# Routed experts: eight stretches of blocks, one per weight slot, conditional weight loads, and the 48-row remainders of two blocks in two row halves

**Profiler page.** The page is one execution under the profiler, slowest core; times in us unless marked ns, Lnnn a source line. Parts: engine busy times, 40 slices in busy tenths (PEclk is TensorE's granted clock), DMA queues, the critical chain, the costliest instruction groups (busy, mean ns, idle before and its releaser), DMA issues. The chain is left out here.

```text
span 1854.6 us, 34622 instructions
## 1 busy us (share of the span) xinstructions
PE 1505.8 (81%) x11492; PEld 1001.0 (54%) x11492; DVE 1305.0 (70%) x2912; ACT 862.6 (47%) x1383; POOL 327.4 (18%) x594
## 2 busy tenths in 40 slices
PE   4577999998665888888788878886999499999990
PEld 2233367776553455555455545555655377777770
DVE  7889677556585999999899989995461133333336
ACT  5300211110155899989899988991211122222220
POOL 0000000000144311111011101110037433333330
PEclk9698999998877899999899989998799799999995
DMA  3110298000235999999999999993122499999987
GB/s 113 70 67 0 63 307 20 1 1 1 72 81 128 156 181 178 183 188 180 167 166 189 185 156 184 176 175 48 43 74 98 139 295 298 296 299 299 297 262 235
DMA packets 564558, 281.49 MB, mean 152 GB/s; under 512 B 469457, under 2 KB 540002, under 8 KB 563266
## 3 DMA queue, kind: packets, MB, share of 16 engines
q1 hardware_dynamic: 553138, 252.92, 64.1%
q0 software_dynamic: 8976, 24.65, 3.5%
q10 hardware_dynamic: 2304, 2.10, 0.3%
HBM read 120.48 MB, written 58.32 MB: 96 GB/s over the span
## 5 line engine op out<-in xcount | busy, mean ns | idle before, releaser
L1097 DVE TENSOR_SCALAR_CACHE_REDUCE c_scores<-c_psS,c_sq 128x1024 f32<-128x1024 f32 x256 | 313.5, 1278 | 35.7 <-PE c_psS L929 35.6
L1097 DVE TENSOR_SCALAR_CACHE_REDUCE ctxT<-c_psS,c_sq 128x1024 f32<-128x1024 f32 x256 | 314.1, 1279 | 6.0 <-PE c_psS L929 4.6
L929 PE MATMUL c_psS<-c_kh,c_qh 48*128 48x512 bf16 x1024 | 202.8, 399 | 119.4 <-DVE c_scores L1097 54.2
L1065 ACT ACTIVATE c_counts<-c_scores,c_row 128x2048 int16<-128x2048 f32 x128 | 255.5, 1996 | 27.8 <-DMA c_countsD<-c_counts 16.4
L1065 ACT ACTIVATE c_counts<-ctxT,c_row 128x2048 int16<-128x2048 f32 x128 | 255.4, 1996 | 15.1 <-DMA c_countsD<-c_counts 12.1
L954 PE MATMUL c_psO<-c_countsD,c_vh 128*32 128x128 f16 x3072 | 217.1, 221 | 0.0
L1653 DVE TENSOR_TENSOR d_b_hidden<-d_b_gate,d_psH 128x128 f32<-128x128 f32 x123 | 35.5, 289 | 237.0 <-ACT d_b_gate L1632 237.0
L954 PEld LDWEIGHTS c_psO<-c_countsD,c_vh 128*32 128x32 f16 x3072 | 186.1, 98 | 0.0
L1589 PE MATMUL d_psH<-d_colsT,d_wide 128*128 128x128 f32 x1476 | 185.2, 276 | 0.0
L1589 PEld LDWEIGHTS d_psH<-d_colsT,d_wide 128*128 128x128 f32 x1476 | 173.1, 188 | 0.7 <-ACT d_colsT L1624 0.4
L989 POOL TENSOR_SCALAR c_row<-c_row 128x1 f32<-128x1 f32 x256 | 73.4, 287 | 565.5 <-DVE c_scores L1097 293.1
(11 more groups left out here) (237 smaller groups left out, 2232.4 us busy)
## 6 DMA issues: line engine op xcount, KB each, us to landing
d_wide<-in_wide_d SPq DMA_DIRECT2D x123, 496.0 KB, 3.8
d_rows_in<-sorted_x SPq DMA_DIRECT2D x123, 130.0 KB, 4.4
sorted_x<-zeros SPq DMA_DIRECT2D x1, 15744.0 KB, 59.6
ctxT<-sorted_y SPq DMA_DIRECT2D x16, 512.0 KB, 5.2
c_qh<-c_qT SPq DMA_DIRECT2D x16, 384.0 KB, 5.0
d_rest<-in_rest_d SPq DMA_DIRECT2D x123, 48.0 KB, 3.7
c_qT<-c_staged SPq DMA_DIRECT2D x16, 256.0 KB, 2.9
c_kT<-c_staged SPq DMA_DIRECT2D x16, 256.0 KB, 3.2
```

Of the source, the lines that this page charges most:

```text
L929: nc.tensor.matmul(psS[:, half, r * BLK:(r + 1) * BLK], qh[rows, q, u, i * P:(i + 1) * P], kh[rows, q, u, half * BLK:(half + 1) * BLK], st ...
L1065: nc.scalar.activation(counts[:, j % RING, :], score_row(j), ACT.Exp, bias=row[:, j % RING, 2:3], scale=-1.0, accum_out=sums[:, q, place:p ...
L1097: nc.vector.tensor_scalar(score_row(j)[:, half * HALFW:(half + 1) * HALFW], psS[:, half, :], sq[:, q, 1, i, u:u + 1], None, ALU.mult, ALU. ...
```

**Timings so far.**

- median of 3 runs: 1845.4 us (1841.91 to 1850.15)
- profiled execution: its time / span in the trace: 1856.33 us / 1854.6 us
- block loop, first transpose to last load of rows: 1468.8 to 1800.3 us
- window 1500 to 1700 us: PE busy, granted clock: 100%, 1.00
- same window: DMA busy share, rate: 0.95, 297 GB/s
- same window: SyncE (SPq) waits at L1317 for the sent rows of its slot: 31.6 us in 57 waits
- start of PE L1597 in two neighbouring blocks: 1601.08 and 1603.84 us
- starts of SPq L1319, where its line waits least: 1516.43, 1518.66 and 1520.89 us

**Reference program.**

```python
def _L1_ffn_ref(hidden_states, gate_w, shared_gate_w, w13, w2, se_gate_up_w, se_down_w):
    TOP_K = 4                              # E = 60 experts, I = 176, H = 256
    x = hidden_states.reshape(-1, H)
    gu = x @ se_gate_up_w.T
    shared = jax.nn.silu(gu[:, :I_sh]) * gu[:, I_sh:] @ se_down_w.T
    shared = shared * jax.nn.sigmoid(x @ shared_gate_w.T)
    probs = jax.nn.softmax((x @ gate_w.T).astype(jnp.float32), axis=-1)
    weights, sel = jax.lax.top_k(probs, TOP_K)
    cw = jnp.zeros((M, E), jnp.float32).at[jnp.arange(M)[:, None], sel].add(weights)

    def step(acc, ews):
        w13_e, w2_e, cw_e = ews
        gu_e = x @ w13_e.T
        h = jax.nn.silu(gu_e[:, :I]) * gu_e[:, I:]
        return (acc + cw_e[:, None] * (h @ w2_e.T), None)
    sparse, _ = jax.lax.scan(step, jnp.zeros((M, H), jnp.float32), (w13, w2, cw.T))
    return (shared + sparse).reshape(orig_shape)
```

**Change tried.** Each weight slot x now gets a contiguous stretch of blocks: 15 each (FULL), and one more for the first three (REMAIN). The loop still takes one block of each slot in turn, so a slot sees the blocks of its stretch one after another. SyncE reads two numbers per block, the expert and whether the block is the first of its expert; the two weight loads carry that second number as a condition and move nothing where it is 0 (the first block of each stretch is always loaded). The 48-row weights and hidden rows of odd slots lie in partitions 64 to 111. The 48-row down matmuls are held back and issued for two blocks, one behind the other, after every second block; the copies out of PSUM then also come two at a time. VectorE computes the new number with three more operations.

```diff
+    FULL = BLOCKS // SLOTS
+    REMAIN = BLOCKS - FULL * SLOTS
...
-    rest = sb("d_rest", [REST, SLOTS, DIM])
+    rest = sb("d_rest", [64 + REST, SLOTS // 2, DIM])
...
-    def load_weights(sp, n, x):
-        expert = sp.value_load(block_expert[0:1, n:n + 1] if isinstance(n, int) else block_expert[0:1, bass.ds(n, 1)],
-                               min_val=0, max_val=MOE - 1)
-        sp.dma_start(wide[:, x, :], g["wide_d"][bass.ds(expert, 1), :, :].rearrange("e p n -> p (e n)")).then_inc(arrived[x], 16)
-        sp.dma_start(rest[:, x, :], g["rest_d"][bass.ds(expert, 1), :, :].rearrange("e i d -> i (e d)")).then_inc(arrived[x], 16)
+    def place(x, it):
+        return x * FULL + min(x, REMAIN) + it
+
+    def rest_rows(x):
+        return slice(64 * (x % 2), 64 * (x % 2) + REST)
+
+    def load_weights(sp, m, x, lane_start):
+        entry = block_expert[0:1, m, :] if isinstance(m, int) else block_expert[0:1, bass.ds(m, 1), :].rearrange("o m a -> o (m a)")
+        expert = sp.value_load(entry[:, 0:1], min_val=0, max_val=MOE - 1)
+        fresh = None if lane_start else sp.value_load(entry[:, 1:2], min_val=0, max_val=1)
+        sp.dma_start(wide[:, x, :], g["wide_d"][bass.ds(expert, 1), :, :].rearrange("e p n -> p (e n)"), cond=fresh).then_inc(arrived[x], 16)
+        sp.dma_start(rest[rest_rows(x), x // 2, :], g["rest_d"][bass.ds(expert, 1), :, :].rearrange("e i d -> i (e d)"), cond=fresh).then_inc(arrived[x], 16)
...
+                link(nc.vector.tensor_scalar(begins[:, :], blocks[:, 1, :], block_no[:, 0:1], None, ALU.is_equal))
+                link(nc.vector.tensor_reduce(be[:, 1:2], begins[:, 0:MOE - 1], AX.X, ALU.max))
+                nc.vector.tensor_copy(be_u[:, 1:2], be[:, 1:2]).then_inc(s["expert_ready"], 1)
...
             with sp.Fori(1, LAST) as it:
                 for x in range(SLOTS):
                     sp.wait_ge(left[x], it * 16)
-                    load(it * SLOTS + x, x)
+                    load_weights(sp, it + place(x, 0), x, False)
+                    load_rows(it + place(x, 0), x)
...
-                nc.tensor.matmul(psY[:, x % 2, 0:DIM], b_hidden[:, x % 2, 0, :], wide[:, x, DOWN0:WCOLS], start=True, stop=False)
-                nc.tensor.matmul(psY[:, x % 2, 0:DIM], b_hidden[0:REST, x % 2, 1, :], rest[:, x, :],
+                nc.tensor.matmul(psY[:, x % 2, 0:DIM], b_hidden[:, x % 2, :], wide[:, x, DOWN0:WCOLS], start=True, stop=False).then_inc(s["b_main"], 1)
+
+            def down_rest(x):
+                nc.tensor.matmul(psY[:, x % 2, 0:DIM], b_rest[rest_rows(x), x // 2 % 2, :], rest[rest_rows(x), x // 2, :],
                                  start=False, stop=True).then_inc(s["b_down"], 1)
...
-                    if not (first and x == 0):
-                        down(n - 1, (x - 1) % SLOTS)
+                    if first and x == 0:
+                        continue
+                    down(n - 1, (x - 1) % SLOTS)
+                    if x % 2 == 0:
+                        down_rest((x - 2) % SLOTS)
+                        down_rest((x - 1) % SLOTS)
...
-                    if not (first and x == 0):
-                        result(n - 1, (x - 1) % SLOTS, it if x else it - 1)
+                    if x % 2 == 0 and not (first and x == 0):
+                        for back in (2, 1):
+                            result(n - back, (x - back) % SLOTS, it if x else it - 1, n)
```

More of the change, by code:

```diff
@@ L1196, in stage_experts @@
     READY = SLOTS - -(-SH_COLS // WCOLS)
+    FULL = BLOCKS // SLOTS
+    REMAIN = BLOCKS - FULL * SLOTS
     scattered_rows, expert_rows = g["sorted_x"], g["sorted_y"]
-    expert_of = nc.dram_tensor("d_expert_of", (P, 1), U32, kind="Internal").ap()
+    expert_of = nc.dram_tensor("d_expert_of", (P, 2), U32, kind="Internal").ap()
     slot_u = sb("d_slot_u", [P, CHOICES], U32)
@@ L1202, in stage_experts @@
     shared_gate = sb("d_shared_gate", [P, TILES])
-    block_expert = sb("d_block_expert", [1, P], U32)
+    block_expert = sb("d_block_expert", [1, P, 2], U32)
     xn_all = sb("d_xn_all", [P, TILES, ROWW])
@@ L1207, in stage_experts @@
         "slots_ready expert_ready expert_out expert_in scattered sw_in up_done silu h_ready down_done added "
-        "rchain tagged passed x_tr x_back b_up b_silu b_h b_down b_y combined stored").split()}
+        "rchain tagged passed x_tr x_back b_up b_silu b_h b_main b_down b_y combined stored").split()}
     layer, tiles_done = 3, 3 * TILES
@@ L1232, in stage_experts @@
     be = sb("d_be", [P, 2])
-    be_u = sb("d_be_u", [P, 1], U32)
+    be_u = sb("d_be_u", [P, 2], U32)
+    begins = sb("d_begins", [P, MOE])
     wide = sb("d_wide", [P, SLOTS, WCOLS])
-    rest = sb("d_rest", [REST, SLOTS, DIM])
+    rest = sb("d_rest", [64 + REST, SLOTS // 2, DIM])
     shared = wide[:, :, :].rearrange("p x n -> p (x n)")[:, READY * WCOLS:READY * WCOLS + SH_COLS]
@@ L1341, in _ @@
             sp.wait_ge(s["expert_out"], 16)
-            sp.dma_start(block_expert[:, :], expert_of.rearrange("p a -> a p")).then_inc(s["expert_in"], 16)
+            sp.dma_start(block_expert[:, :, :].rearrange("o p a -> o (p a)"), expert_of.rearrange("p a -> (p a)").unsqueeze(0)).then_inc(s["expert_in"], 16)
             sp.wait_ge(s["expert_in"], 16)
             for x in range(READY):
-                load_weights(sp, x, x)
+                load_weights(sp, place(x, 0), x, True)
         @block.gpsimd
@@ L1472, in blocks_of_experts @@
                 link(nc.vector.reduce_sum(be[:, 0:1], blocks[:, 3, :], AX.X))
-                nc.vector.tensor_scalar(be_u[:, :], be[:, 0:1], float(MOE - 1), None, ALU.min).then_inc(s["expert_ready"], 1)
+                nc.vector.tensor_scalar(be_u[:, 0:1], be[:, 0:1], float(MOE - 1), None, ALU.min)
+                link(nc.vector.tensor_scalar(begins[:, :], blocks[:, 1, :], block_no[:, 0:1], None, ALU.is_equal))
+                link(nc.vector.tensor_reduce(be[:, 1:2], begins[:, 0:MOE - 1], AX.X, ALU.max))
+                nc.vector.tensor_copy(be_u[:, 1:2], be[:, 1:2]).then_inc(s["expert_ready"], 1)
                 link(nc.vector.tensor_tensor(blocks[:, 2, :], blocks[:, 1, :], blocks[:, 0, :], ALU.subtract))
@@ L1519, in stage_experts @@
     b_gate = sb("d_b_gate", [P, 2, 2, P])
-    b_hidden = sb("d_b_hidden", [P, 2, 2, P])
+    b_hidden = sb("d_b_hidden", [P, 2, P])
+    b_rest = sb("d_b_rest", [64 + REST, 2, P])
     rows_out = sb("d_rows_out", [P, SLOTS, DIM])
@@ L1525, in stage_experts @@
     psY = sc.enter_context(nc.psum_tensor("d_psY", [P, 2, BLK], F32))
-    LAST = -(-BLOCKS // SLOTS) - 1
-    REMAIN = BLOCKS - LAST * SLOTS
+    LAST = FULL
     IN = 3 * 16
@@ L1531, in _, with load_rows @@
         def _(sp):
[L1532 to L1537, removed]
+            def load_rows(m, x):
+                r = slice(m * P, (m + 1) * P) if isinstance(m, int) else bass.ds(m * P, P)
                 sp.dma_start(rows_in[:, x, :], scattered_rows[r, :]).then_inc(arrived[x], 16)
             for x in range(SLOTS):
[L1541 to L1544, removed]
+                if x >= READY:
+                    load_weights(sp, place(x, 0), x, True)
+                load_rows(place(x, 0), x)
             with sp.Fori(1, LAST) as it:
@@ L1547, in _ @@
                     sp.wait_ge(left[x], it * 16)
-                    load(it * SLOTS + x, x)
+                    load_weights(sp, it + place(x, 0), x, False)
+                    load_rows(it + place(x, 0), x)
             for x in range(REMAIN):
                 sp.wait_ge(left[x], LAST * 16)
-                load(LAST * SLOTS + x, x)
+                load_weights(sp, place(x, LAST), x, False)
+                load_rows(place(x, LAST), x)
         @block.gpsimd
@@ L1616, in _ @@
             down(BLOCKS - 1, REMAIN - 1)
+            down_rest(REMAIN - 1)
         @block.scalar
@@ L1651, in gated, with result @@
                 if not isinstance(n, int) or n >= 2:
-                    dve.wait_ge(s["b_down"], n - 1)
-                nc.vector.tensor_tensor(b_hidden[:, x % 2, 0, :], b_gate[:, x % 2, 0, :], psH[:, x % 2, P:2 * P], ALU.mult)
-                nc.vector.tensor_tensor(b_hidden[0:REST, x % 2, 1, :], b_gate[0:REST, x % 2, 1, :], psH[64:64 + REST, x % 2, 2 * P:3 * P],
+                    dve.wait_ge(s["b_main"], n - 1)
+                nc.vector.tensor_tensor(b_hidden[:, x % 2, :], b_gate[:, x % 2, 0, :], psH[:, x % 2, P:2 * P], ALU.mult)
+                if not isinstance(n, int) or n >= 4:
+                    dve.wait_ge(s["b_down"], n - 2 - x % 2)
+                nc.vector.tensor_tensor(b_rest[rest_rows(x), x // 2 % 2, :], b_gate[0:REST, x % 2, 1, :], psH[64:64 + REST, x % 2, 2 * P:3 * P],
                                         ALU.mult).then_inc(s["b_h"], 1)
-            def result(n, x, it):
-                dve.wait_ge(s["b_down"], n + 1)
+            def result(n, x, it, done):
+                dve.wait_ge(s["b_down"], done)
                 if not isinstance(it, int) or it >= 1:
@@ L1673, in _ @@
             steps(LAST, False, REMAIN)
```

(2 more changed lines are left out.)

**After the run.** Run time went up by 1.5%.

The changed kernel takes 1875.2 us (median, 1871.45 to 1880.03) against 1847.7 us before (now the median of four runs): ratio 1.0149, 95% interval 1.013 to 1.0168. It is slower by about 27 us. Nearly the whole difference lies in the block loop.

What follows compares the result with a forecast made beforehand. SyncE was to become the block loop's limit: 2.32 + 0.5 + 0.1 us, less 0.1 to 0.3 us, about 2.65 us per block, 0.1 us under before, some 12 us over 115 blocks; forecast 1833 us, range 1795 to 1870.

Steps and rivals of the forecast that it cites:

- SyncE's term: SyncE's work per block in the block loop: 2.32 + 0.5 + 0.1 us, less 0.1 to 0.3 us, giving about 2.65 us.
- a second read: SyncE's extra read per block: 0.27 us, plus a register step of about 0.15 us and its check, put at 0.5 us.
- two conditions: Register work on SyncE for the conditions of a block's two weight loads, put at 0.1 us per block.
- cheap skipped loads: Skipped weight loads may be cheaper for SyncE to issue, returning 0.1 to 0.3 us per block on average.
- The forecast gain: Block loop at about 2.65 us per block, 0.1 us under before, some 12 us over 115 blocks.
- The strongest way to the other side: Skipped loads cost full issue and even slots' round trip stays near 13 us: 3.0 us per block, 1873 us; slower 0.3.
- the round trip: Slot's other limit: pairing holds even blocks one more block; less DMA load should shorten the 4.9 and 4.4 us landings enough.
- TensorE's part: TensorE in the block loop, 2.76 us per block before, was to fall to 2.0 to 2.3 us.
- the two savings: On TensorE: half the 0.33 us stops, about 0.3 us less per block, and up to half the 48-row matmul time.
- The bytes saved: Weight loads: at most 67 of 123 remain, some 30 of 98 MB fall away, 1.8 us per block at the old rate.

**Why the prediction was wrong.**

The forecast was 1833 us (1795 to 1870) and faster; the kernel takes 1875.2 us and is slower by 1.5%.

**The main cause** is SyncE, the engine that issues the loop's transfers. Its work per block rose from 2.32 us to 2.99 us, more than the 2.75 us per block at which TensorE paced the loop before, so the loop now runs at 2.97 us per block: 0.22 us times 122 steps is the loss. In 200 us of the loop SyncE waited 0.3 us for a free slot, against 31.6 us before. With the same conditional loads, but without the pairing of the 48-row matmuls, the kernel took 1871.9 us, and SyncE did not wait at all; with both numbers of a block packed in one word that SyncE reads once, that form fell to 1849.3 us, the time of the kernel before.

**Which engine would limit.** The prediction said that TensorE would be eased and SyncE would become the limit. That was right, and it names the cause of the loss.

**The step that failed is the size of SyncE's term.** It was put together as 2.32 us of work before, 0.5 us for a second read, 0.1 us for two conditions, less some 0.27 us for cheap skipped loads: 2.65 us. Measured from start to start of SyncE's instructions, as means over 114 steps of the loop, the read is 0.70 us where 0.5 was put (0.66 us undisturbed): each of its instructions is followed by a gap of 0.03 to 0.05 us, and it has two register steps, not one. The conditions cost 0.19 us where 0.1 was put (address steps of 0.15 and 0.13 us, which were 0.05 and 0.04 us). The first read became 0.04 us longer, which the sum left out. Skipped loads give back 0.27 us on average, as assumed. With 2.34 us before over the same steps, waits left out, the sum is 2.34 + 0.70 + 0.19 + 0.04 - 0.27 = 3.00 us, and the loop shows 2.99 us. The forecast gain was 0.1 us per block, less than the error of 0.34 us in this term, the largest part of which is a read taken from instruction durations almost without the gaps between them.

**The strongest way to the other side** was given as 3.0 us per block and 1873 us. It comes close to the result by luck, since neither of its two causes made the loss: skipped loads as dear to issue as real ones, and too long a round trip of the slots. The first is false (0.07 us against 0.34 us). The second is not what limits the changed kernel, where the next weight load of a slot starts 4.1 us (even slots) and 5.4 us (odd slots, medians) after the slot was free. The least is 1.6 us, most of it SyncE's own two reads; SyncE is behind by the rest.

**But the round trip is real and was priced too low.** The prediction noted that the pairing holds even blocks for one more block, and trusted the lighter DMA load to make up for it. With the pairing alone, all weights loaded and one read, the kernel took 1871.3 us: even blocks were copied out 11.9 us after their transpose instead of 8.8 us, TensorE waited for rows and SyncE for free slots, and the pace was 2.94 us. In the whole change this loss does not add to SyncE's: with the pairing it took 1875.2 us, without it 1871.9 us. It may show where SyncE is relieved: the whole change with the packed read took 1838.6 us, 0.7% under the kernel before, at 2.67 us per block where TensorE could do 2.38 us. What part of this rest is the round trip stays open.

**TensorE's part was right in kind, and its gain somewhat smaller.** These are the 48-row matmuls of one block before and the transpose behind them (start, duration):

```profile
1601.61 0.70 PE L1598 MATMUL d_psY<-d_rest,d_b_hidden 48*128 48x256 f32 x2
...
1602.24 0.44 PE L1579 MATMUL d_psX<-ident,d_rows_in 128*128 128x128 f32 x2
```

This is the changed kernel's TensorE over two blocks in which it did not wait (start, duration):

```profile
1605.38 0.44 PE L1589 MATMUL d_psX<-ident,d_rows_in 128*128 128x128 f32 x2
1605.65 1.49 PE L1599 MATMUL d_psH<-d_colsT,d_wide 128*128 128x128 f32 x12
1606.98 0.60 PE L1607 MATMUL d_psY<-d_wide,d_b_hidden 128*128 128x256 f32 x2
1607.42 0.38 PE L1589 MATMUL d_psX<-ident,d_rows_in 128*128 128x128 f32 x2
1607.64 1.49 PE L1599 MATMUL d_psH<-d_colsT,d_wide 128*128 128x128 f32 x12
1608.97 0.60 PE L1607 MATMUL d_psY<-d_wide,d_b_hidden 128*128 128x256 f32 x2
1609.49 0.70 PE L1610 MATMUL d_psY<-d_rest,d_b_rest 48*128 48x256 f32 x4
1610.13 0.44 PE L1589 MATMUL d_psX<-ident,d_rows_in 128*128 128x128 f32 x2
```

Two blocks take 4.75 us, 2.38 us each, a little over the 2.0 to 2.3 us foreseen. The four 48-row matmuls of two blocks take 0.70 us, as long as the two of one block before. The stop of 0.33 us around the 48-row matmuls comes twice in two blocks instead of four times. The prediction added the two savings, and they do not add up in full: from the first 48-row matmul to the next transpose, stop included, it was 0.63 us in every block and is 0.64 us in every second one. The Trainium skill, TensorEngine Tiling (Array Packing), section Key Properties, says that a change of the tiling mode drains TensorE. The stops of this trace stand at the changes between 128-row and 48-row matmuls, which fits; no run separates this cause from others. The bytes saved (34.5 MB, forecast 30) were nearly right, but DMA was not the limit: without pairing and with one read, half of the weight loads were dropped for no gain.

**What to carry to other kernels.**

An engine that only issues transfers has a time per step as any other; read its whole sequence, with register steps, reads and the gaps between them, from start to start in the trace, before adding to it. Here the second engine worked 2.32 us for each 2.76 us of the first, and the 0.67 us that came on top undid the 0.38 us gained on the first. Batching results in pairs lengthened the time for which a slot of the ring is held (from 8.8 to 11.9 us between transpose and copy), and with all weights loaded this ring of eight slots then set the pace, with waits at both of its ends. No run here has more slots.

**What the runs showed of the hardware.**

A transfer whose condition is false costs SyncE 0.07 us to issue, against 0.34 us for one that moves data. The condition made the address step of each such transfer longer by 0.09 to 0.11 us. A read of one number from SBUF into a register took 0.27 us for the load and 0.66 us with the steps around it. The Trainium skill, DMA: Bandwidth & Descriptors, section Latency and other measured facts, gives a floor of about 600 ns for `tensor_load`. The whole sequence here fits that; the instruction by itself does not, and for it the measured 0.27 us decides. Matmuls on partitions 0 to 47 and 64 to 111 ran side by side: the two first ones of a pair start 7 ns apart, and the four of two blocks take 0.70 us, as the two of one block did. At a DMA share of 0.51 instead of 0.95, the sent rows landed after 2.6 us instead of 4.9 us (medians in the window 1500 to 1700 us).
